# A two-layer graph network on one core: the second pass over the edges is pipelined one group deeper

## The chip, the cores and the metric

The program runs on one core of one Trainium2 chip. The metric is the device time of one execution in microseconds (us); several executions are timed and the median is taken. One more execution is profiled, and every row shown here is from that one.

## The reference

There are 3125 nodes with 128 features and 103,125 directed edges (`src`, `dst`), sorted by destination. A first layer is a transformer convolution with softmax attention over each node's edges, two layer norms and a feed-forward block. A second layer, which this change is about, makes a message for every edge out of the sender's features, the edge's direction and weights that a small network computes from the edge's length, and sums the messages by receiver:

```python
    emb = _radial_embedding(edge_length)                 # 8 values per edge
    h = jax.nn.silu(emb @ mlp_w0 + mlp_b0)               # first layer, 64 wide
    h = jax.nn.silu(h @ mlp_w1 + mlp_b1)                 # second layer, 64 wide
    w = (h @ mlp_w2 + mlp_b2).reshape(-1, 4, MUL)        # edge weights, 4 x 32
    ss = xs[senders]                                     # gathered rows
    vv = xv[senders]
    m0 = w[:, 0] * ss
    m1 = w[:, 1][:, :, None] * ss[:, :, None] * Y1[:, None, :]
    m2 = w[:, 2][:, :, None] * vv
    m3 = w[:, 3] * (jnp.einsum('emc,ec->em', vv, Y1) / SQ3)
    mid_s = jnp.concatenate([m0, m3], axis=1)
    mid_v = jnp.concatenate([m1, m2], axis=1)
    msg_s = jax.ops.segment_sum(mid_s, receivers, num_segments=num_nodes)
    msg_v = jax.ops.segment_sum(mid_v, receivers, num_segments=num_nodes)
```

Two small products, a residual and a last layer norm end the computation.

## The kernel before

The edges are cut into tiles of 128 (an edge per partition), and four tiles make a group of 512 edges, "quad" in the code: `NQ` = 202 groups. The kernel goes over them twice, once for attention (first pass) and once for the second layer (second pass, from about 1380 us to 2403 us); between the passes and behind the second one stand dense stages over the nodes. Each engine's program is written out by hand, and engines are kept in step by semaphores alone; nothing is reordered by a scheduler.

For each group q of the second pass there are these steps:

- GpSimd (POOL) issues four indirect DMAs, line 346, which gather the senders' rows from the table `up_tab` into one of `RING` = 16 slots of `upr` (in the tensor `rows`). From the 16th group on it first waits on `g_used`, until VectorE (DVE) has used the group that held the slot.
- SyncE (SP) loads the 8 x 512 embeddings of two groups, a unit, into `embb` (two slots).
- TensorE (PE) computes the hidden layers of a unit (`hidden1`, line 540, and `hidden2`, line 546, each with a silu by ScalarE (ACT), lines 718 and 724), and for each group the edge weights into PSUM (`edge_weights`, lines 553 and 556). They have two PSUM banks, so they wait on `w_used`, which DVE raises near the end of its work on group q-2.
- ACT makes the group's one-hot matrices `hot2` (`one_hots`, lines 601 and 604), two slots.
- DVE makes the messages `MA` and `MB` (two slots) in eight operations, lines 1027 to 1048; the first needs only the gathered rows, the second needs the edge weights.
- PE multiplies messages by one-hots (`sum_quad`, line 567), eight products into the banks 4 to 7, which two groups share in turn. Since DVE's sums are read from there, `sum_quad(q)` waits until the sums of group q-2 are added.
- DVE adds the four sums of a group into the accumulator `acc` at the group's columns (`add2`, line 1012), each addition waiting for the one before it. In the kernel before, the additions of group q-1 stand between the operations of group q. The columns come from registers that `bases` loads.

In the trace the buffer numbers are left out: `hots` stands for all that lies in that tensor (`MA`, `MB`, `h1s`, `h2s`, `embb`, `vy`, `ub`, `tb`), and `hotT` for the one-hots of the second pass. A matmul on f32 shows as two records, so that the eight products of line 567 are 16 records.

## Time and profile before

| | |
|---|---|
| median of 3 runs | 2441.38 us (2437.64 to 2453.65) |
| the profiled execution | 2447.44 us |
| its span, first to last instruction | 2445.6 us |
| mean granted TensorE clock, share of 2.4 GHz | 0.898 |
| busy: PE / DVE / POOL / ACT | 79% / 68% / 64% / 49% |

The busy shares are means over both passes and the dense stages, which have different limits. What a change in the second pass is worth has to be read from that pass alone.

### The profile page before, as it was taken

How to read it: one execution, taken by the hardware profiler on the slowest of the kernel's cores; microseconds unless marked ns; L12 is line 12 of the kernel's file. 1: busy time of each engine (PE TensorE's matmuls, PEld its weight loads, DVE VectorE, ACT ScalarE, POOL GpSimd, SP SyncE). 2: the span in 40 equal slices, each digit the busy share in tenths (PEclk: the TensorE clock that was granted, in tenths of full speed). 3: DMA queues.
4: the chain of work that ended last, by engine and by line, in shares of the span. 5: the costliest groups of instructions: out<-in, count | busy, mean ns of one | idle time of the engine just before them, and what ended most of it. 6: DMA issues, size and time to landing. Idle time of an engine off the chain costs nothing.

```text
span 2445.6 us, 42938 instructions
## 1 busy us (share of the span) xinstructions
PE 1923.1 (79%) x12714; PEld 1574.1 (64%) x12714; DVE 1651.1 (68%) x4388; ACT 1191.6 (49%) x2929; POOL 1565.3 (64%) x1621
## 2 busy tenths in 40 slices
PE   4027787777777777767799899899898989889898
PEld 3027777766777766666665666666666766667666
DVE  4117777777777777777642377777777777777774
ACT  2045555566556655555233354454445444545451
POOL 4605777777777777777000377777777777777770
PEclk8557988899888999999988799999999999999996
DMA  8944555555555555555000222222222222222221
GB/s 263 109 115 137 159 155 154 155 159 158 153 155 156 161 155 156 154 153 143 2 0 1 52 57 57 57 57 57 57 57 57 57 57 57 57 57 57 57 56 33
DMA packets 202188, 241.25 MB, mean 99 GB/s; under 512 B 42235, under 2 KB 159100, under 8 KB 201446
## 3 DMA queue, kind: packets, MB, share of 16 engines
q0 software_dynamic: 64640, 158.96, 24.6%
q1 hardware_dynamic: 137318, 79.55, 12.1%
q8 instruction: 104, 1.70, 0.3%
q14 instruction: 126, 1.03, 0.1%
HBM read 226.40 MB, written 11.94 MB: 97 GB/s over the span
## 4 chain that ended last, share of the span: by engine, by line
POOL 47%; issue 22%; PE 17%; DVE 6%; ACT 5%; DMA 2%; SPq 0%; DVEq 0%; POOLq 0%; ACTq 0%
POOL rows L346 31%; POOL rows L333 16%; PE ps L397 4%; PE ps L388 3%; PE ps L379 2%; ACT hots L601 2%; DVE acc L849 2%; PE ps L497 2%; PE ps L488 1%; PE ps L518 1%; ACT hots L604 1%; PE ps L479 1%; PE ps L513 1%; ACT exb L625 1%; DMA rows<-kv_tab,src_col 1%
## 5 line engine op out<-in xcount | busy, mean ns | idle before, releaser
L333 POOL DMA_INDIRECT rows<-kv_tab,src_col x808 | 794.6, 983 | 364.2 <-issue 267.3
L346 POOL DMA_INDIRECT rows<-up_tab,src_col x808 | 764.9, 947 | 391.7 <-issue 245.9
L567 PE MATMUL ps<-hotT,hots 128*128 128x128 f32 x3232 | 452.1, 298 | 92.9 <-DVE hots L1048 92.7
L567 PEld LDWEIGHTS ps<-hotT,hots 128*128 128x128 f32 x3232 | 411.7, 207 | 128.0 <-DVE hots L1048 121.4
L849 DVE TENSOR_TENSOR acc<-acc,ps 128x256 f32 x808 | 335.4, 415 | 212.0 <-PE ps L397 187.2
L397 PE MATMUL ps<-hots,msg 128*128 128x128 f32 x1616 | 338.0, 293 | 8.3 <-DVE msg L834 7.9
L388 PE MATMUL ps<-qwin,hotT 128*128 128x128 f32 x1616 | 251.0, 307 | 116.6 <-issue 95.8
L1012 DVE TENSOR_TENSOR acc<-acc,ps 128x256 f32 x808 | 332.7, 412 | 8.1 <-PE ps L567 6.6
L397 PE MATMUL ps<-hots,exb 128*128 128x128 f32 x1616 | 330.3, 288 | 0.0
L388 PEld LDWEIGHTS ps<-qwin,hotT 128*128 128x128 f32 x1616 | 231.9, 221 | 119.0 <-issue 106.4
L618 ACT COPY hotT<-ps 128x512 f32<-128x512 f32 x202 | 117.8, 583 | 374.2 <-PE ps L379 360.2
L1027 DVE TENSOR_TENSOR hots<-rows,yvec 128x384 f32<-128x384 f32 x202 | 114.7, 568 | 246.8 <-DMA rows<-up_tab,src_col 246.8
L397 PEld LDWEIGHTS ps<-hots,msg 128*128 128x128 f32 x1616 | 268.6, 209 | 13.3 <-DVE msg L834 11.6
L397 PEld LDWEIGHTS ps<-hots,exb 128*128 128x128 f32 x1616 | 264.5, 206 | 0.0
L601 ACT ACTIVATE hotT<-consts,nrel 128x128 f32<-128x128 f32 x808 | 255.6, 389 | 5.5 <-PE ps L567 5.5
L601 ACT ACTIVATE hots<-consts,nrel 128x128 f32<-128x128 f32 x808 | 257.8, 392 | 0.0
L556 PEld LDWEIGHTS ps<-weights,hots 64*128 64x128 f32 x1616 | 197.2, 189 | 88.0 <-issue 88.0
L819 DVE TENSOR_TENSOR work<-ps,rows 128x512 f32<-128x512 f32 x202 | 139.4, 690 | 155.8 <-PE ps L388 109.2
L556 PE MATMUL ps<-weights,hots 64*128 64x128 f32 x1616 | 236.1, 287 | 0.0
L379 PE MATMUL ps<-consts,hots 128*128 128x128 f32 x808 | 144.4, 307 | 90.2 <-ACT hots L604 89.2
L718 ACT ACTIVATE hots<-ps,vecs 128x512 f32<-128x512 f32 x101 | 69.4, 687 | 249.9 <-PE ps L540 249.9
L724 ACT ACTIVATE hots<-ps,vecs 128x512 f32<-128x512 f32 x101 | 69.4, 687 | 248.5 <-PE ps L546 248.5
(140 smaller groups left out, 2494.1 us busy)
## 6 DMA issues: line engine op xcount, KB each, us to landing
qwin<-q_tab SPq DMA_DIRECT2D x808, 64.0 KB
rows<-kv_tab,src_col POOLq DMA_INDIRECT x808
rows<-up_tab,src_col POOLq DMA_INDIRECT x808, 2.5
acc<-r_far SPq DMA_DIRECT2D x16, 202.0 KB
emb_rows<-acc SPq DMA_DIRECT2D x16, 202.0 KB
hots<-emb_rows SPq DMA_DIRECT2D x202, 16.0 KB
kv_tab<-rows SPq DMA_DIRECT2D x12, 256.0 KB, 2.8
dst_lanes<-in_dst_lanes SPq DMA_DIRECT2D x26, 65.0 KB
```

The costliest lines, as they stand in the source:

```text
L333: nc.gpsimd.indirect_dma_start(kvr[:, q % RING, k, :], None, kv_tab, bass.IndirectOffsetOnAxis(src_col[:, t:t + 1].bitcast(U32), 0)).then_ ...
L346: nc.gpsimd.indirect_dma_start(upr[:, q % RING, k, :], None, up_tab, bass.IndirectOffsetOnAxis(src_col[:, t:t + 1].bitcast(U32), 0)).then_ ...
L379: mm = pe.transpose(ps[:, 0, k * P:(k + 1) * P], hot_of[:, q % HOTS, k, :], ident)
L388: mm = pe.matmul(ps[:, 1 + q % 2, k * P:(k + 1) * P], hotT[:, q % 2, k, :], qwin[:, q % 4, k, :], start=True, stop=True)
L397: mm = pe.matmul(ps[:, 4 + 2 * (j % 2) + k // 2, (2 * (k % 2) + m) * P:(2 * (k % 2) + m + 1) * P], left[:, j % 2, k, :], hot_of[:, j % HOT ...
L556: mm = pe.matmul(ps[:, 2 + q % 2, k * P:(k + 1) * P], h2s[64 * half:64 * half + 64, u, k * P:(k + 1) * P], weights[64 * half:64 * half + 6 ...
L567: mm = pe.matmul(ps[:, 4 + 2 * (q % 2) + k // 2, (2 * (k % 2) + m) * P:(2 * (k % 2) + m + 1) * P], left[:, q % 2, k, :], hot2[:, q % 2, k, ...
L601: op = nc.scalar.activation(to[:, k, :], iota, ACT.Square, bias=nrel[:, q * QT + k:q * QT + k + 1])
L618: nc.scalar.copy(hotT[:, q % 2].rearrange("p t e -> p (t e)"), ps[:, 0, :]).then_inc(hotT_ready, 1)
L819: v.tensor_tensor(work[:, q % 2, :].rearrange("p (t f) -> p t f", t=QT), ps[:, 1 + q % 2, :].rearrange("p (t f) -> p t f", t=QT), kvr[:, q ...
L849: v.tensor_tensor(to, to, ps[:, 4 + 2 * (j % 2) + k // 2, (k % 2) * 256:(k % 2) * 256 + 256] .rearrange("p (m f) -> p m f", m=2), ALU.add) ...
L1012: v.tensor_tensor(to, to, ps[:, 4 + 2 * (q % 2) + k // 2, (k % 2) * 256:(k % 2) * 256 + 256] .rearrange("p (m f) -> p m f", m=2), ALU.add) ...
```

## The change

Nothing is added to or taken from the arithmetic of any engine. What changes is how far each engine runs ahead in the second pass, and how many slots there are for it.

- `MA`, `MB`, `h2s` and `embb` get three slots instead of two; `hot2` gets four, in a free part of `rows` instead of `hotT`. The ring of 16 gather slots stays.
- SP loads embeddings three units deep; its wait on `h1_mm` is a unit looser.
- PE computes the hidden layers of unit n two units ahead instead of one, and stands the edge weights of group q+1 ahead of the sums of group q-1.
- ACT makes the one-hots of group q+1 before the silu of the unit two ahead, and waits only for the sums of group q-3.
- DVE adds the sums of group q-2 between the operations of group q, and those of the last two groups behind the loop.

TensorE's order in mid-pass, before: `L567` are the sums, `L540` and `L546` the hidden layers, `L553` and `L556` the edge weights. The sums shown first are of group q-1, behind the edge weights of group q.

```order
L540 MATMUL ps<-hots,weights 128x512 [waits h1_sb,e_in0]
L553 MATMUL ps<-b2rep,ones 128x512 [waits w_used,h2_sb]
L556 MATMUL ps<-weights,hots 128x128 x4
L567 MATMUL ps<-hotT,hots 128x128 [waits acc2_step,hot2_ready,msgs_ready]
L567 MATMUL ps<-hotT,hots 128x128 x7
L546 MATMUL ps<-hots,weights 128x512 [waits h2_sb,h1_sb]
L553 MATMUL ps<-b2rep,ones 128x512 [waits w_used,h2_sb]
L556 MATMUL ps<-weights,hots 128x128 x4
```

The same stretch now:

```order
L553 MATMUL ps<-b2rep,ones 128x512 [waits w_used,h2_sb]
L556 MATMUL ps<-weights,hots 128x128 x4
L540 MATMUL ps<-hots,weights 128x512 [waits h1_sb,e_in2]
L567 MATMUL ps<-rows,hots 128x128 [waits acc2_step,hot2_ready,msgs_ready]
L567 MATMUL ps<-rows,hots 128x128 x7
L553 MATMUL ps<-b2rep,ones 128x512 [waits w_used,h2_sb]
L556 MATMUL ps<-weights,hots 128x128 x4
L546 MATMUL ps<-hots,weights 128x512 [waits h2_sb,h1_sb]
```

The rows are the same and two have changed places: a hidden layer now stands behind the edge weights, which belong to a group further ahead. The order does not tell the group numbers; the diff does.

The only rows of DVE that stand in another place are at the two ends of the pass. Its last ones before: the last addition of group 200, and then the registers (`TENSOR_LOAD`) and the four additions of the last group, 201 (an `ISA` row carries the waits of the addition behind it).

```order
L1012 ISA [waits acc2_step]
L1012 TENSOR_TENSOR acc<-acc,ps 128x2x128
L809 TENSOR_LOAD base_i
L1012 ISA [waits acc2_step,sum2_ready]
L1012 TENSOR_TENSOR acc<-acc,ps 128x2x128
L1012 ISA [waits acc2_step]
L1012 TENSOR_TENSOR acc<-acc,ps 128x2x128
L1012 ISA [waits acc2_step,sum2_ready]
L1012 TENSOR_TENSOR acc<-acc,ps 128x2x128
L1012 ISA [waits acc2_step]
L1012 TENSOR_TENSOR acc<-acc,ps 128x2x128
```

And now (the lines have moved by 11); the first addition is one of group 199:

```order
L1023 ISA [waits acc2_step]
L1023 TENSOR_TENSOR acc<-acc,ps 128x2x128
L820 TENSOR_LOAD base_i
L1023 ISA [waits acc2_step,sum2_ready]
L1023 TENSOR_TENSOR acc<-acc,ps 128x2x128
L1023 ISA [waits acc2_step]
L1023 TENSOR_TENSOR acc<-acc,ps 128x2x128
L1023 ISA [waits acc2_step,sum2_ready]
L1023 TENSOR_TENSOR acc<-acc,ps 128x2x128
L1023 ISA [waits acc2_step]
L1023 TENSOR_TENSOR acc<-acc,ps 128x2x128
L820 TENSOR_LOAD base_i
```

Behind the second `TENSOR_LOAD` the four additions of group 201 follow. Behind the last message operation of the loop there are now nine additions where there were five.

The diff, with the reservations that only change a slot number left out:

```diff
-        MA = hotf[:, 0:2 * QC].rearrange("p (b t f) -> p b t f", b=2, t=QT)
-        MB = hotf[:, 2 * QC:4 * QC].rearrange("p (b t f) -> p b t f", b=2, t=QT)
-        h1s = hotf[:, 4 * QC:6 * QC].rearrange("p (b n) -> p b n", b=2)
-        h2s = hotf[:, 6 * QC:8 * QC].rearrange("p (b n) -> p b n", b=2)
-        embb = hotf[:, 8 * QC:10 * QC].rearrange("p (b n) -> p b n", b=2)
-        vy = hotf[:, 10 * QC:10 * QC + 2 * 384].rearrange("p (b t f) -> p b t f", b=2, t=QT)
-        ub = hotf[:, 12 * QC:12 * QC + 256].rearrange("p (b t f) -> p b t f", b=2, t=QT)
-        tb = hotf[:, 13 * QC:13 * QC + 512].rearrange("p (b t f) -> p b t f", b=4, t=QT)
-        hot2 = hotT[:]
+        MA = hotf[:, 0:3 * QC].rearrange("p (b t f) -> p b t f", b=3, t=QT)
+        MB = hotf[:, 3 * QC:6 * QC].rearrange("p (b t f) -> p b t f", b=3, t=QT)
+        h1s = hotf[:, 6 * QC:8 * QC].rearrange("p (b n) -> p b n", b=2)
+        h2s = hotf[:, 8 * QC:11 * QC].rearrange("p (b n) -> p b n", b=3)
+        embb = hotf[:, 11 * QC:14 * QC].rearrange("p (b n) -> p b n", b=3)
+        vy = hotf[:, 14 * QC:14 * QC + 2 * 384].rearrange("p (b t f) -> p b t f", b=2, t=QT)
+        ub = hotf[:, 15 * QC + 256:16 * QC].rearrange("p (b t f) -> p b t f", b=2, t=QT)
+        tb = hotf[:, 16 * QC:17 * QC].rearrange("p (b t f) -> p b t f", b=4, t=QT)
+        hot2 = rowsf[:, RING * QC:(RING + 4) * QC].rearrange("p (b t f) -> p b t f", b=4, t=QT)
...
-                if n >= 2:
-                    sp.wait_ge(h1_mm, n - 1)
+                if n >= 3:
+                    sp.wait_ge(h1_mm, n - 2)
...
@@ -549,7 +549,7 @@
                 pe.wait_ge(h2_sb, q // 2 + 1)
                 if q >= 2:
                     pe.wait_ge(w_used, q - 1)
-                half, u = q % 2, (q // 2) % 2
+                half, u = q % 2, (q // 2) % 3
...
             hidden1(0)
             hidden2(0)
-            for n in range(NQ // 2):
-                ahead = n + 1 < NQ // 2
-                if ahead:
-                    hidden1(n + 1)
-                edge_weights(2 * n)
-                if n:
-                    sum_quad(2 * n - 1)
-                if ahead:
-                    hidden2(n + 1)
-                edge_weights(2 * n + 1)
-                sum_quad(2 * n)
-            sum_quad(NQ - 1)
+            hidden1(1)
+            hidden2(1)
+            edge_weights(0)
+            for q in range(NQ + 1):
+                if q + 1 < NQ:
+                    edge_weights(q + 1)
+                n = q // 2 + 2
+                if n < NQ // 2:
+                    if q % 2 == 0:
+                        hidden1(n)
+                    else:
+                        hidden2(n)
+                if q:
+                    sum_quad(q - 1)
 
...
             def silu2(n):
                 act.wait_ge(h2_mm, n + 1)
-                if n >= 2:
-                    act.wait_ge(w_mm, 2 * n - 2)
-                nc.scalar.activation(h2s[:, n % 2, :], ps[:, 1, :], ACT.Silu, bias=vec(V_MB1)).then_inc(h2_sb, 1)
+                if n >= 3:
+                    act.wait_ge(w_mm, 2 * n - 4)
+                nc.scalar.activation(h2s[:, n % 3, :], ps[:, 1, :], ACT.Silu, bias=vec(V_MB1)).then_inc(h2_sb, 1)
+
+            def make_hots2(q):
+                if q >= 4:
+                    act.wait_ge(sum2_ready, QT * (q - 3))
+                one_hots(q, hot2[:, q % 4], square2_ready, hot2_ready)
 
             silu1(0)
             silu2(0)
-            for n in range(NQ // 2):
-                for half, silu in enumerate((silu1, silu2)):
-                    q = 2 * n + half
-                    if n + 1 < NQ // 2:
-                        silu(n + 1)
-                    if q >= 2:
-                        act.wait_ge(sum2_ready, QT * (q - 1))
-                    one_hots(q, hot2[:, q % 2], square2_ready, hot2_ready)
+            silu1(1)
+            silu2(1)
+            make_hots2(0)
+            for q in range(NQ):
+                if q + 1 < NQ:
+                    make_hots2(q + 1)
+                n = q // 2 + 2
+                if n < NQ // 2:
+                    if q % 2 == 0:
+                        silu1(n)
+                    else:
+                        silu2(n)
             layer_norm(3)
...
             for q in range(NQ):
-                b = q % 2
-                if q:
-                    base = bases(q - 1)
+                b, b3 = q % 2, q % 3
+                if q >= 2:
+                    base = bases(q - 2)
...
                 dve.wait_ge(vy_ready, q + 1)
                 v.tensor_tensor(tb[:, 2 * b], vyb[:, :, 0], vyb[:, :, 1], ALU.add).then_inc(t1_ready, 1)
-                if q:
-                    add2(q - 1, 0, base)
                 if q >= 2:
-                    dve.wait_ge(sum2_ready, QT * (q - 1))
-                v.tensor_tensor(MA[:, b, :, 0:32], w[:, :, 0:32], ss, ALU.mult)
+                    add2(q - 2, 0, base)
+                if q >= 3:
+                    dve.wait_ge(sum2_ready, QT * (q - 2))
+                v.tensor_tensor(MA[:, b3, :, 0:32], w[:, :, 0:32], ss, ALU.mult)
                 dve.wait_ge(t1_ready, q + 1)
                 v.tensor_tensor(tb[:, 2 * b + 1], tb[:, 2 * b], vyb[:, :, 2], ALU.add).then_inc(t2_ready, 1)
-                if q:
-                    add2(q - 1, 1, base)
...
-                if q:
-                    add2(q - 1, 3, base)
-            base = bases(NQ - 1)
-            for k in range(QT):
-                add2(NQ - 1, k, base)
+                if q >= 2:
+                    add2(q - 2, 3, base)
+            for q in (NQ - 2, NQ - 1):
+                base = bases(q)
+                for k in range(QT):
+                    add2(q, k, base)
```

## Rows read from the trace of the kernel before

**Rows 1.** Costliest groups: busy us, mean ns, idle before.

```profile
L346 POOL DMA_INDIRECT rows<-up_tab,src_col x808 | 764.9, 947 | 391.7 <-issue 245.9
```

**Rows 2.** The chain that ended last, from 1300 us on, by line.

```profile
by line: POOL rows L346 66.6%; issue 21.6%; PE ps L497 2.8%; PE ps L488 1.8%; PE ps L479 1.4%; PE ps L518 0.7%; DMA up_tab<-work 0.7%; PE ps L592 0.6%; PE ps L593 0.5%; PE ps L513 0.5%; DMA rows<-up_tab,src_col 0.4%; DVE rows L997 0.3%; PE 
```

**Rows 3.** Gathers of the second pass: durations in ns, idle before.

```profile
L346 POOL DMA_INDIRECT rows<-up_tab,src_col x808: 940/944/1325, 1380.2 to 2390.1; - x162
...
  issue: 245.9, 807
```

**Rows 4.** Waits, 1340 to 2400 us: total us, times, longest.

```profile
ACT hots L718 <- PE ps L540: 249.9, 101, 4.8
...
DVE hots L1027 <- DMA rows<-up_tab,src_col: 246.8, 197, 18.1
...
PE ps L567 <- DVE hots L1048: 92.7, 146, 2.2
...
DVE acc L1012 <- PE ps L567: 5.9, 7, 1.9
```

**Rows 5.** Stretches: busy us by engine, TensorE clock, DMA share, GB/s.

```profile
1500.00:1600.00 100.00, 88.78 (x542) 64.62 (x541) 76.30 (x240) 49.67 (x122) 75.62 (x81) 0.98 0.23 56
1600.00:1700.00 100.00, 92.70 (x540) 69.17 (x539) 76.37 (x240) 49.27 (x121) 75.70 (x80) 0.93 0.22 57
2386.70:2407.20 20.50, 17.15 (x61) 13.10 (x60) 10.01 (x29) 1.91 (x5) 3.40 (x4) 0.50 0.11 16
2407.20:2424.30 17.10, 16.57 (x54) 7.94 (x52) 7.98 (x13) 5.02 (x8) 0.00 (x0) 1.00 0.00 0
2424.30:2441.40 17.10, 16.43 (x77) 16.47 (x78) 3.78 (x12) 1.98 (x8) 0.00 (x0) 0.50 0.14 53
```

**Rows 6.** Mid-pass in order of time: start us, us, engine, line.

```profile
2000.70 2.05 PE L567 MATMUL ps<-hotT,hots 128*128 128x128 f32 x16 [0.61 <-DVE hots L1048]
2000.89 0.94 POOL L346 DMA_INDIRECT rows<-up_tab,src_col  x1 [0.30 <-issue]
...
2002.27 0.56 DVE L1027 TENSOR_TENSOR hots<-rows,yvec 128x384 f32<-128x384 f32 x1 [1.28 <-DMA rows<-up_tab,src_col]
...
2003.65 0.38 PE L553 MATMUL ps<-b2rep,ones 3*128 3x512 bf16 x1
...
2003.95 1.16 PE L556 MATMUL ps<-weights,hots 64*128 64x128 f32 x8
```

**Rows 7.** Order of time at the end of the pass.

```profile
2390.07 0.94 POOL L346 DMA_INDIRECT rows<-up_tab,src_col  x1 [0.30 <-issue]
...
2394.19 0.56 DVE L1027 TENSOR_TENSOR hots<-rows,yvec 128x384 f32<-128x384 f32 x1 [2.77 <-DMA rows<-up_tab,src_col]
...
2397.12 0.55 DVE L1048 TENSOR_TENSOR hots<-hots,yvec 128x384 f32<-128x384 f32 x1
2397.59 0.42 DVE L1012 TENSOR_TENSOR acc<-acc,ps 128x256 f32 x1
...
2397.73 3.79 PE L567 MATMUL ps<-hotT,hots 128*128 128x128 f32 x16 [2.18 <-DVE hots L1048]
2399.94 0.97 DVE L1012 TENSOR_TENSOR acc<-acc,ps 128x256 f32 x2 [1.94 <-PE ps L567]
2401.65 0.98 DVE L1012 TENSOR_TENSOR acc<-acc,ps 128x256 f32 x2 [0.73 <-PE ps L567]
...
2402.68 2.07 PE L592 MATMUL ps<-acc,weights 128*128 128x512 f32 x2 [1.17 <-DVE acc L1012]
```

**Rows 8.** Order of time at the start of the pass.

```profile
1386.58 0.56 DVE L1027 TENSOR_TENSOR hots<-rows,yvec 128x384 f32<-128x384 f32 x1 [18.06 <-DMA rows<-up_tab,src_col]
...
1387.53 0.63 PE L553 MATMUL ps<-b2rep,ones 3*128 3x512 bf16 x1
...
1390.20 0.29 DVE L1029 TENSOR_TENSOR hots<-ps,rows 128x128 f32<-128x128 f32 x1 [3.06 <-PE ps L556]
```

**Rows 9.** Gathers of the first pass: durations in ns.

```profile
L333 POOL DMA_INDIRECT rows<-kv_tab,src_col x808: 940/946/2615, 27.3 to 1158.3; - x162
```

24 lines of the change are left out of this document (13 added, 11 removed).

## The prediction

> **What bounds the kernel now.** I began with the chain of work that ended last, because the second pass is the only part that changes. From 1300 us on its head is one line, the gathers of line 346, with "issue" behind it [rows 2]. "Issue" there means that GpSimd waited for nothing the profile shows and simply took its time between two instructions. The gather line itself says the same: 808 gathers, 940 ns at least and 944 in the median, and 245.9 us of issue in 807 gaps, 0.305 us each [rows 3]. So a gather comes every 0.947 + 0.305 = 1.252 us [rows 1, 3]. Counted from the first start to the last, (2390.1 - 1380.2) / 807 is 1.251 us, which makes 5.01 us for a group of four [rows 3]. The two agree, so nothing else holds the gathers up: between the first and the last there is no wait for `g_used`, that is, the ring of 16 slots was never full.
>
> Next come the waits of the others in that stretch, to see whether anyone holds GpSimd indirectly. VectorE waits 246.8 us for gathered rows, 197 of 202 times. It waits for TensorE's sums 7 times in the whole pass, 5.9 us together. TensorE waits 92.7 us for VectorE's last message operation (line 1048), and ScalarE waits for TensorE [rows 4]. These waits are links of one chain whose head is the gather: each engine has time left. In 100 us of mid-pass TensorE is busy 88.78, VectorE 76.30 and ScalarE 49.67 us [rows 5]; for a group of 5.01 us that is 4.44, 3.82 and 2.49 us. TensorE is the nearest to the limit, with 0.57 us to spare at a clock of 0.98.
>
> **The change part by part.** The sum is made against the profiled execution, 2447.44 us with 1.8 us outside its span of 2445.6. That one lies 6.1 us over the median of 2441.38, and the three timed runs lie 16 us apart.
>
> *The gathers, 1010 us.* No instruction of GpSimd is added, removed or moved; its only wait in the loop is on `g_used`, which was never late. Change: 0. It could be better by at most what gathers take over their shortest time, 764.9 - 808 x 0.940 = 5.4 us [rows 1, 3], and nothing in the change acts on that.
>
> *Edge weights ahead of the sums.* TensorE does the same matmuls in another order. Before, it stands in mid-pass at line 567 for 0.61 us until VectorE's line 1048 is done, and the next edge weights start at 2003.65, behind the sums and a hidden layer [rows 6]. Now it does 0.38 + 1.16 us of edge weights [rows 6] as soon as `w_used` comes, which is one VectorE operation (0.55 us, [rows 7]) before the messages are ready. The wait at line 567 goes, since 1.54 us of edge weights cover that operation and the addition behind it (0.42 us, [rows 7]), for which the sums now wait too: `sum_quad(q-1)` needs the additions of group q-3, and these end at the very end of VectorE's turn q-1. In its place comes a wait of the edge weights for `w_used`, of 5.01 - 4.44 = 0.57 us a group at most, some 90 to 115 us over the pass. Behind that wait the next hidden layer and the sums are queued on TensorE, and VectorE needs both only a turn later. Change: 0, and the cover is the slack before the next gather, 1.28 us of VectorE a group [rows 6].
>
> *Is the new loop shorter than a group?* VectorE's turn q needs edge weights and sums of TensorE's iteration q-1, and iteration q+1 needs turn q. Two groups thus cost one iteration and one turn, 4.44 + 3.82 = 8.26 us, 4.1 a group, under 5.01. The old loop (sums of a group, additions, messages, sums of the next) held too, since VectorE waited for sums only 7 times [rows 4]. Neither is what limits.
>
> *One-hots and hidden layers ahead.* ScalarE has 5.01 - 2.49 = 2.5 us free a group; its 249.9 us at line 718 [rows 4] move to other places. SP issues the same 202 loads, three units deep; it has no other work in the pass, and its queue is not GpSimd's. Change: 0.
>
> *The start of the pass.* TensorE now does `hidden2(1)`, with the silu it needs, before the first edge weights. Before, VectorE waited from the first rows (1386.58) until 1390.20 for them [rows 8]. `hidden2(1)` is 128x512, as line 592 is at the low clock, 1.0 us a record and two records [rows 7], so I put 2 us, and 4 us with the silu. VectorE starts that much later. The cover is the ring: GpSimd has to stop only if VectorE is about 15 groups, 75 us, behind. VectorE then needs 3.82 us for a group that arrives each 5.01, and has caught up after some four groups. Change: 0, and 4 us if it had to be paid.
>
> *The end of the pass.* Here the order counts, since everything behind the last gather is on the path. The last rows land at 2394.19, the last message is made at 2397.67, the sums run 2397.73 to 2401.52 and the last two additions end at 2402.63 [rows 7]. None of these steps is moved, but the four additions of group 200 now stand behind the last message instead of in the turn of group 201. Four additions take 0.97 + 0.98 = 1.95 us [rows 7], from about 2398.0 to 2400.0. Before, VectorE was idle there, 1.94 us, until the first two sums [rows 7]. So they lie beside the sums' matmuls, and the last pair waits for TensorE until 2401.65 as before. Change: 0 at this low clock. At the high one, where the sums take 2.05 us instead of 3.79 [rows 6, 7], eight additions take 3.9 us and up to 1.95 us shows. The turn of group 201 itself stays as long, as it adds group 199 instead. I take +0.5 us, with -1 and +2 as ends.
>
> Sum: 2447.44 + 0.5 in the profiled execution; from the median, 2441.38 + 0.5, so **2442 us**.
>
> **The rivals.** *The clock of the tail, faster.* Behind the last gather the time hangs on TensorE's clock: it stood at 0.50 (1.2 GHz) from 2386.7 to 2407.2 and again from 2424.3 to 2441.4, and at 1.00 in between [rows 5]. The first fall came when TensorE had begun to have pauses before each group of sums, 2.18 us before the last one [rows 7]. If the closed waits kept the clock up, the low time behind 2397.7, 9.5 + 17.1 us, would shrink at most to half: -13 us, 2429 us. Against it: the pauses at the end come from the last gather, and the hidden layers, which filled some of them, now end two units earlier. The same mechanism turned round, 17.1 us at the low clock instead of the high, is at most +17 us, and I put +8, 2450 us.
>
> The Trainium skill (TensorE: Matmul & The Clock Gate, "A second HAM failure mode: psum-queue depth-cycling") says that short idle times between groups of matmuls, as banks are handed round, let the clock oscillate, which speaks for a gain beyond the waits themselves. By that rule the whole pass would show 1.00; the trace has such dips, 0.98 and 0.93 in two stretches [rows 5], but the gathers pace the pass, so that only the tail can turn it into time.
>
> *TensorE falls below the pace, slower.* A group costs TensorE 4.44 us. At the low clock the sums take 3.79 / 2.05 = 1.85 times as long [rows 6, 7], so a group costs about 8.2. It keeps pace with 5.01 us while the low clock has less than 24% of the time, a mean of 0.88. If the new places of the pauses brought the pass to a mean of 0.85, a group would cost 5.15 us and the pass 202 x 0.14 = 29 us more, 2471 us. For it: the first half of the pass already varies between 0.98 and 0.93. Against it: at the low clock TensorE is busy without a pause, and in every dip so far the clock came back.
>
> *GpSimd is held up by VectorE, slower.* In the first pass single gathers took up to 2615 ns with a median of 946 [rows 9], so a gather can be stretched; in the second the longest is 1325 [rows 3]. If VectorE's operations, now at other moments, stretched one gather of each group by 1.325 - 0.944 us, that is 202 x 0.38 = 77 us, 2518 us. Against it: VectorE ran at 76% of that time beside gathers, and the median lies 4 ns over the minimum.
>
> The Trainium skill (SBUF — State Buffer, "SBUF: two separate sides") says that VectorE's two-port operations lock GpSimd out while it writes the descriptors of its own DMAs. By it the order of VectorE's work could matter for the gathers; the spread of 940 to 944 ns in [rows 3] shows no such lock for these operations, f32 with two inputs.
>
> *The change does nothing of what it says* would give 2441 as well; the written-out order shows that it does it.
>
> **How the numbers follow.** Forecast (paced by gathers, tail within a few us): 0.78. Tail at a kinder clock, about 2430: 0.08. Tail at a worse one, about 2450: 0.08. TensorE below the pace, 2471: 0.03. Gathers stretched: 0.02. Something that shortens the gathers: 0.01. What a measurement of this kernel can tell from no change is about 1%, 24 us; both tail cases lie within it. So faster 0.01, same 0.94, slower 0.05. The range is that of the forecast, the runs' own spread (2437.64 to 2453.65) moved by -1 to +2, and widened below for part of the kinder tail: 2433 to 2453 us.
>
> **What would show it.** Right: line 346 again with 808 gathers, a median of 944 ns and 246 us of issue; VectorE's wait for gathered rows within 230 to 250 us; TensorE's wait at the sums gone and one of some 100 us at the edge weights, on `w_used`; nine additions behind VectorE's last message. Wrong: a wait of GpSimd on `g_used`, TensorE at 100% of mid-pass, VectorE waiting for sums or edge weights, or a gather median other than 944.

## The result, and the profile of the changed kernel

The changed kernel takes 2498.15 us, median of ten runs from 2469.70 to 2513.87, against 2445.50 us for ten runs of the kernel before beside it (2437.64 to 2453.65). The ratio is 1.0192, with an interval of 1.0159 to 1.0225: slower, by 1.6 to 2.3%. (Ratios are taken over whole sets of runs, with a 95% interval, and can differ by some 0.2% from the quotient of two medians.) The profiled execution took 2507.92 us, 0.4% above that median; its mean granted clock over the whole kernel, 0.824, is the lowest of this kernel's executions, but none of them is over 0.848, and none of the kernel before in the four sets below is under 0.885, so the lower clock is in all of them. Its span is 2506.1 us, and all differences below are made against the profiled execution of before (2447.44, span 2445.6).

The page of the changed kernel, parts 1, 2, 4 and 5 (in part 2 the second pass begins in the 23rd of the 40 digits):

```profile
PE 2102.5 (84%) x12714; PEld 1725.2 (69%) x12714; DVE 1661.5 (66%) x4388; ACT 1191.6 (48%) x2929; POOL 1584.5 (63%) x1621
...
PE   5037777777778777777898999999999999999998
...
PEclk7558998988988888998888777787787787778778
...
PE 67%; issue 10%; DVE 8%; ACT 7%; POOL 4%; DMA 1%; DVEq 1%; SPq 1%; ACTq 0%
...
L346 POOL DMA_INDIRECT rows<-up_tab,src_col x808 | 790.0, 978 | 385.4 <-issue 241.7
```

TensorE is at 9 tenths or more in every slice that lies wholly in the second pass, and the clock it was granted is 7 or 8 tenths there. It has the same 12714 matmuls as before. VectorE, ScalarE and GpSimd do the same number of operations as before too, within the few records that a trace can lack, so nothing was added. What changed is who ends last. The chain of work that ended last, from 1300 us on, by line:

```profile
by line: PE ps L567 39.7%; PE ps L556 21.5%; PE ps L546 12.5%; PE ps L540 9.0%; PE ps L553 6.2%; PE ps L497 2.2%; PE ps L488 1.5%; PE ps L479 1.3%; PE ps L518 0.8%; PE ps L513 0.7%; DVE acc L1023 0.6%; DMA up_tab<-work 0.6%; PE ps L594 0.5%
```

Before, 66.6% of this chain was the gather line and 21.6% its issue time [rows 2]. Now the gather line is not in it. The five lines of TensorE's loop make 88.9%: the sums (567), the edge weights (553 and 556) and the hidden layers (540 and 546). The reason is in the stretches, first 100 us of mid-pass, then nearly the whole pass; the second fence has the same stretch of the kernel before.

```profile
1500.00:1600.00 100.00, 100.00 (x508) 75.11 (x507) 72.83 (x226) 45.55 (x110) 76.27 (x78) 0.80 0.22 55
1400.00:2380.00 980.00, 980.00 (x4974) 736.83 (x4974) 713.50 (x2208) 456.72 (x1106) 747.16 (x765) 0.80 0.22 55
```

```profile
1400.00:2380.00 980.00, 891.26 (x5316) 657.97 (x5315) 752.83 (x2360) 488.15 (x1182) 741.30 (x783) 0.96 0.22 57
```

TensorE has no idle time at all, where it had 11.2 us in 100 before [rows 5], and yet it does fewer matmuls in the same time, 4974 instead of 5316, as its granted clock fell from 0.96 to 0.80. Of its two levels, 1.2 and 2.4 GHz, it was on the lower one for some 40% of the pass. The order of time shows both levels. First TensorE at the low one, then, some 15 us later, at the high one:

```profile
1906.87 0.60 PE L553 MATMUL ps<-b2rep,ones 3*128 3x512 bf16 x1
1907.40 2.07 PE L556 MATMUL ps<-weights,hots 64*128 64x128 f32 x8
1909.40 2.07 PE L546 MATMUL ps<-hots,weights 128*128 128x512 f32 x2
1911.27 3.62 PE L567 MATMUL ps<-rows,hots 128*128 128x128 f32 x16
1914.82 0.47 PE L553 MATMUL ps<-b2rep,ones 3*128 3x512 bf16 x1
...
1923.59 0.39 PE L553 MATMUL ps<-b2rep,ones 3*128 3x512 bf16 x1
1923.90 1.16 PE L556 MATMUL ps<-weights,hots 64*128 64x128 f32 x8
1924.99 1.12 PE L540 MATMUL ps<-hots,weights 16*128 16x512 f32 x2
1926.04 2.05 PE L567 MATMUL ps<-rows,hots 128*128 128x128 f32 x16
1928.02 0.38 PE L553 MATMUL ps<-b2rep,ones 3*128 3x512 bf16 x1
...
1932.27 0.39 PE L553 MATMUL ps<-b2rep,ones 3*128 3x512 bf16 x1
```

A group is from one line 553 to the next: 7.95 us at the low clock (with a second hidden layer, line 546), 4.43 us with a first hidden layer and 4.25 with a second at the high one, 4.34 in the mean. No row has a wait behind it. With 40% of the time at the low clock a group takes 1 / (0.6/4.34 + 0.4/7.95) = 5.30 us. Over the pass it is the same number: from the first edge weights (1387.98) to the end of the last sums (2460.79 + 2.02) are 1074.8 us for 202 groups, 5.32 us each. The same stretch of the kernel before took 1014.0 us (1387.53 to 2401.52, [rows 7, 8]), 5.02 us each, which is the 5.01 of the gathers. So TensorE has become the slower of the two, by 0.30 us a group, 61 us in 202.

The waits between 1340 and 2460 us (total us, times, longest) say who stands behind it:

```profile
ACT hots L726 <- PE ps L546: 328.4, 101, 5.2
DVE acc L1023 <- PE ps L567: 257.9, 197, 3.3
...
DVE hots L1040 <- PE ps L556: 31.3, 45, 6.0
DVE hots L1038 <- DMA rows<-up_tab,src_col: 18.2, 1, 18.2
```

VectorE (lines 1023, 1038, 1040 and 1052 were 1012, 1027, 1029 and 1041) waited 197 times for gathered rows before [rows 4]; now it waits for them once, at the very first, and 197 times for sums, 257.9 us. The wait of line 567 for line 1048 (now 1059), 92.7 us [rows 4], is gone from the matmuls, but no wait at the edge weights took its place. The gathers themselves:

```profile
L346 POOL DMA_INDIRECT rows<-up_tab,src_col x808: 940/944/1337, 1377.6 to 2412.6; - x162
...
  issue: 241.7, 793
...
  DVE hots L1052: 4.3, 14
```

Line 1052 frees the slots of the ring (`g_used`). The 14 gaps put down to it are 0.3 us each, as long as the 793 others, so GpSimd lost nothing to a full ring. The gathers' median is the 944 ns of before [rows 3], but their sum rose from 764.9 to 790.0 us. This cost nothing, since TensorE was later than GpSimd anyway: the ring let GpSimd run ahead of its consumers by some 45 us, as the end of the pass shows:

```profile
2412.64 0.94 POOL L346 DMA_INDIRECT rows<-up_tab,src_col  x1 [0.30 <-issue]
...
2459.77 0.55 DVE L1059 TENSOR_TENSOR hots<-hots,yvec 128x384 f32<-128x384 f32 x1
...
2460.79 2.02 PE L567 MATMUL ps<-rows,hots 128*128 128x128 f32 x16 [1.39 <-DVE acc L1023]
2460.84 0.98 DVE L1023 TENSOR_TENSOR acc<-acc,ps 128x256 f32 x2 [0.20 <-DVE acc L1023]
...
2464.37 0.98 DVE L1023 TENSOR_TENSOR acc<-acc,ps 128x256 f32 x2 [0.20 <-DVE acc L1023]
2465.40 1.12 PE L594 MATMUL ps<-acc,weights 128*128 128x512 f32 x2 [2.59 <-DVE acc L1023]
```

Before, the first matmul behind the pass stood 12.6 us after the start of the last gather (2390.07 to 2402.68, [rows 7]); now it stands 52.8 us after it. The pass, from its first gather to that matmul, took 2402.68 - 1380.18 = 1022.5 us and takes 2465.40 - 1377.64 = 1087.8. The 65.3 us between them are the 60.8 of the slower groups (1074.8 - 1014.0), 3.0 at the start (next rows: the first edge weights came 10.3 us behind the first gather instead of 7.35, [rows 3, 8]) and 1.4 behind the last sums. The first gather came 2.5 us earlier and what lies behind the pass took 40.7 instead of 42.9 us, so that the span grew by 60.5.

```profile
1384.08 0.56 DVE L1038 TENSOR_TENSOR hots<-rows,yvec 128x384 f32<-128x384 f32 x1 [18.21 <-DMA rows<-up_tab,src_col]
...
1387.98 0.60 PE L553 MATMUL ps<-b2rep,ones 3*128 3x512 bf16 x1
...
1390.63 0.29 DVE L1040 TENSOR_TENSOR hots<-ps,rows 128x128 f32<-128x128 f32 x1 [5.99 <-PE ps L556]
```

### The profile page after: what moved, and what is told of

Read it like the earlier page. It is cut to its first block, busy times and chain, and to the rows that moved or that the text cites. A ratio compares the mean times of both kernels' runs of the same rounds, so it can differ in the third digit from the quotient of the medians.

```text
span 2506.1 us, 42937 instructions
## 1 busy us (share of the span) xinstructions
PE 2102.5 (84%) x12714; PEld 1725.2 (69%) x12714; DVE 1661.5 (66%) x4388; ACT 1191.6 (48%) x2929; POOL 1584.5 (63%) x1621
## 4 chain that ended last, share of the span: by engine, by line
PE 67%; issue 10%; DVE 8%; ACT 7%; POOL 4%; DMA 1%; DVEq 1%; SPq 1%; ACTq 0%
PE ps L567 19%; PE ps L556 10%; PE ps L397 7%; PE ps L546 6%; PE ps L388 5%; POOL rows L333 4%; PE ps L540 4%; PE ps L379 4%; PE ps L553 3%; DVE acc L860 3%; ACT hots L603 3%; PE ps L497 1%; ACT hots L606 1%; ACT exb L627 1%; PE ps L488 1%
## 5 line engine op out<-in xcount | busy, mean ns | idle before, releaser
L346 POOL DMA_INDIRECT rows<-up_tab,src_col x808 | 790.0, 978 | 385.4 <-issue 241.7
L567 PEld LDWEIGHTS ps<-rows,hots 128*128 128x128 f32 x3232 | 489.4, 235 | 148.0 <-issue 89.0
L567 PE MATMUL ps<-rows,hots 128*128 128x128 f32 x3232 | 510.9, 324 | 1.4 <-DVE acc L1023 1.4
L388 PE MATMUL ps<-qwin,hotT 128*128 128x128 f32 x1616 | 259.9, 314 | 113.8 <-issue 93.0
L397 PE MATMUL ps<-hots,msg 128*128 128x128 f32 x1616 | 348.2, 301 | 8.6 <-DVE msg L845 7.9
L397 PEld LDWEIGHTS ps<-hots,msg 128*128 128x128 f32 x1616 | 278.8, 216 | 14.6 <-DVE msg L845 12.5
L556 PE MATMUL ps<-weights,hots 64*128 64x128 f32 x1616 | 275.5, 319 | 0.0
L556 PEld LDWEIGHTS ps<-weights,hots 64*128 64x128 f32 x1616 | 232.1, 218 | 57.3 <-issue 57.3
L603 ACT ACTIVATE hots<-consts,nrel 128x128 f32<-128x128 f32 x808 | 257.9, 392 | 0.0
L603 ACT ACTIVATE rows<-consts,nrel 128x128 f32<-128x128 f32 x808 | 255.5, 389 | 2.4 <-PE ps L567 2.4
L379 PEld LDWEIGHTS ps<-consts,hots 128*128 128x128 f32 x808 | 101.4, 156 | 106.4 <-ACT hots L606 104.0
```

Of the source, the lines that this page charges most:

```text
L346: nc.gpsimd.indirect_dma_start(upr[:, q % RING, k, :], None, up_tab, bass.IndirectOffsetOnAxis(src_col[:, t:t + 1].bitcast(U32), 0)).then_ ...
L379: mm = pe.transpose(ps[:, 0, k * P:(k + 1) * P], hot_of[:, q % HOTS, k, :], ident)
L388: mm = pe.matmul(ps[:, 1 + q % 2, k * P:(k + 1) * P], hotT[:, q % 2, k, :], qwin[:, q % 4, k, :], start=True, stop=True)
L397: mm = pe.matmul(ps[:, 4 + 2 * (j % 2) + k // 2, (2 * (k % 2) + m) * P:(2 * (k % 2) + m + 1) * P], left[:, j % 2, k, :], hot_of[:, j % HOT ...
L556: mm = pe.matmul(ps[:, 2 + q % 2, k * P:(k + 1) * P], h2s[64 * half:64 * half + 64, u, k * P:(k + 1) * P], weights[64 * half:64 * half + 6 ...
L567: mm = pe.matmul(ps[:, 4 + 2 * (q % 2) + k // 2, (2 * (k % 2) + m) * P:(2 * (k % 2) + m + 1) * P], left[:, q % 3, k, :], hot2[:, q % 4, k, ...
```

## The experiments

The question was why the granted clock falls, and which part of the change does it. Times are medians; "ratio" is to runs of the kernel before on the same chip, whose medians were 2447.14, 2445.46, 2443.78 and 2454.65 us in the four sets. The mid-pass rows of each set are from the stretch 1400 to 2380 us (1400 to 2100 where gathers are left out). "Time at the low clock" is added up over the clock that each record of TensorE between 1430 and 2370 us carries: 75 us in the kernel before, 375 us in the changed one.

**Which part of the change?** `adds_later` is the kernel before with the additions alone moved a group later (messages in three slots). `pe_ahead` has TensorE's new order alone, with the silus that go with it; one-hots are as before, and the additions of group q-1 still stand inside VectorE's turn q. `no_pe_ahead` is the changed kernel with TensorE's loop and the silus put back, one-hots and additions left as changed. `before_unpaced` leaves out three of four gathers of the kernel before, so that nothing paces TensorE from outside.

```diff
 adds_later, against before
-                if q:
-                    base = bases(q - 1)
+                if q >= 2:
+                    base = bases(q - 2)
 pe_ahead, against before: the loop below, two one-hot slots
-            for n in range(NQ // 2):
...
+            for q in range(NQ + 1):
+                if q + 1 < NQ:
+                    edge_weights(q + 1)
...
 before_unpaced, against before
-                for k in range(QT):
+                for k in range(1):
-                dve.wait_ge(g_in[q % RING], 16 * QT * (q // RING + 1))
+                dve.wait_ge(g_in[q % RING], 16 * (q // RING + 1))
```

> The kernel before with one part alone: VectorE adds the sums of group q-2 in turn q and MA and MB have three slots; TensorE's and ScalarE's order is that of before. Theory 'order' (the clock falls because edge weights and hidden layers stand further ahead on TensorE): time as before, 2445 us, clock in the pass 0.95 to 0.97. Theory 'adds' (the clock falls because the additions no longer stand between messages and the next sums, so that TensorE's wait comes at another place): slower, 2490 us, clock near 0.80. Theory 'start' (TensorE never catches up after its longer start): as before, the start is unchanged.

> The kernel before with the other part: edge weights a group ahead, hidden layers two units ahead, three slots for embeddings and second hidden layers; additions a group behind and one-hots as before. Theory 'order': slower, 2490 us, clock in the pass near 0.80. Theory 'adds': as before, 2445 us. Theory 'start': slower, about 2490 us.

> The changed kernel with TensorE's order (and the silus') put back: additions a group later and one-hots a group ahead stay. Theory 'order' and theory 'start': back to 2445 us with a clock near 0.96. Theory 'adds': stays at 2490 us, clock near 0.80.

> The kernel before with three of the four gathers of each group left out in the second pass (their rows keep what was in the buffer), so that gathers come every 1.25 us a group and TensorE or VectorE paces the pass. Theory 'saturation' (a TensorE without pauses is what brings the clock down, whatever the order): clock near 0.80 in the pass, about 5.1 us a group, total about 2440 to 2480 us. If the order decides: the clock stays over 0.95 and the pass takes 4.3 to 4.5 us a group, total about 2310 us.

Measured: `adds_later` 2442.16 us, ratio 0.9983 (0.9951 to 1.0015). `no_pe_ahead` 2445.47 us, 0.9981 (0.9952 to 1.0009). Both are the kernel before again. `pe_ahead` 2928.19 us, 1.2005 (1.1937 to 1.2073). `before_unpaced` 2303.12 us, 0.9414 (0.9374 to 0.9454). Mid-pass of `pe_ahead` and of `before_unpaced`:

```profile
1400.00:2380.00 980.00, 832.59 (x3573) 623.60 (x3573) 509.10 (x1589) 342.99 (x793) 565.31 (x574) 0.72 0.16 41
```

```profile
1400.00:2100.00 700.00, 700.00 (x4400) 518.06 (x4400) 621.91 (x1956) 404.11 (x978) 158.51 (x163) 1.00 0.08 20
```

The loss comes with TensorE's order and goes with it. One-hots ahead and additions later cost nothing. The last row is the important one: with the old order TensorE ran 700 us without any idle time at a clock of 1.00, at 700 / (4400 / 27 matmuls a group) = 4.30 us a group. So the idea that a TensorE without pauses is what lowers the clock falls. The Trainium skill (TensorE: Matmul & The Clock Gate, "What's actually happening") says that the clock follows how busy the array has been recently; by the busy share alone the changed kernel's 100% should have had the better clock than the 91% of before, and it had the worse one, 0.80 against 0.96.

`pe_ahead` shows what the later additions are for. In order of time:

```profile
2003.00 3.78 PE L567 MATMUL ps<-hotT,hots 128*128 128x128 f32 x16
...
2005.21 0.42 DVE L1018 TENSOR_TENSOR acc<-acc,ps 128x256 f32 x1 [3.63 <-PE ps L567]
...
2007.10 0.94 POOL L346 DMA_INDIRECT rows<-up_tab,src_col  x1 [2.60 <-DVE hots L1047]
...
2007.68 0.58 PE L553 MATMUL ps<-b2rep,ones 3*128 3x512 bf16 x1 [0.90 <-DVE hots L1052]
```

With edge weights ahead, the sums of group q-1 end late, VectorE's turn q waits for them (3.63 us here), the next edge weights wait for that turn, and the ring fills up. The waits run round in a circle, which moving the additions opens.

**Which piece of TensorE's order, and is it the clock?** `hidden_behind` is the kernel before with nothing but each hidden layer moved behind the edge weights beside it. `hidden_first` is the changed kernel with the hidden layer ahead of the edge weights in each iteration. `wide_hidden1` is the changed kernel with the first hidden layer over all 128 rows of the array instead of 16; the other 112 rows of the weights hold zeros, so the product is the same. `after_unpaced` leaves out three of four gathers of the changed kernel.

```diff
 hidden_behind, against before
+                edge_weights(2 * n)
                 if ahead:
                     hidden1(n + 1)
-                edge_weights(2 * n)
...
+                edge_weights(2 * n + 1)
                 if ahead:
                     hidden2(n + 1)
-                edge_weights(2 * n + 1)
 hidden_first, against after
-                if q + 1 < NQ:
-                    edge_weights(q + 1)
...
+                if q + 1 < NQ:
+                    edge_weights(q + 1)
                 if q:
                     sum_quad(q - 1)
 wide_hidden1, against after
-                pe.matmul(ps[:, 0, :], weights[0:2 * NB, W_M0:W_M0 + P], embb[0:2 * NB, n % 3, :], start=True, stop=True).then_inc(h1_mm, 1)
+                pe.matmul(ps[:, 0, :], weights[:, W_M0:W_M0 + P], embb[:, n % 3, :], start=True, stop=True).then_inc(h1_mm, 1)
```

> The changed kernel with one swap on TensorE: in each iteration the hidden layer stands ahead of the edge weights, as in the kernel before, and not between edge weights and sums; the depth (two units, a group) stays. Theory 'place' (the clock falls because hidden layer and edge weights stand so that the stretch without sums ends in the hidden layer): back to about 2445 us, clock in the pass over 0.93. Theory 'start' (the longer start leaves TensorE behind and it never recovers): stays near 2495 us. Theory 'depth' (running further ahead is what does it): stays near 2495 us.

> The kernel before with the reverse swap alone: hidden layer behind the edge weights, one unit ahead as before. Theory 'place': slower, 2480 to 2500 us, clock in the pass near 0.80. Theories 'start' and 'depth': as before, 2445 us.

> The changed kernel with the first hidden layer's product taken over all 128 rows of the array instead of 16 (the added weights are zeros, the added rows of the embeddings are what the buffer holds, so the result is the same and so is the number of columns and the time of a matmul at a given clock). Theory 'rows' (the falls come because this product uses few rows beside the edge weights with 64): clock back over 0.93 and about 2445 us. If only idle time or the place counts: stays near 2495 us.

> The changed kernel with three of four gathers of each group left out, as in the run of the kernel before. If the clock of 0.80 belongs to this order and not to the pace: about 5.1 to 5.2 us a group, clock 0.80, total 2470 to 2500 us, against 2303 us for the kernel before. If the gathers' pace is needed for the falls: about 2310 us.

Measured: `hidden_behind` 2512.11 us, ratio 1.0241 (1.0194 to 1.0287). `hidden_first` 2446.86 us, 0.9990 (0.9965 to 1.0015). `wide_hidden1` 2445.46 us, 0.9997 (0.9967 to 1.0028). `after_unpaced` 2501.76 us, 1.0223 (1.0169 to 1.0278). Mid-pass of the four, in that order:

```profile
1400.00:2380.00 980.00, 980.00 (x4945) 738.25 (x4943) 712.40 (x2199) 454.01 (x1098) 746.24 (x768) 0.80 0.22 55
```

```profile
1400.00:2380.00 980.00, 911.51 (x5297) 672.68 (x5296) 748.23 (x2348) 491.67 (x1190) 742.03 (x782) 0.94 0.22 57
```

```profile
1400.00:2380.00 980.00, 875.47 (x5320) 674.11 (x5318) 751.01 (x2359) 487.33 (x1180) 741.99 (x782) 0.96 0.22 57
```

```profile
1400.00:2100.00 700.00, 700.00 (x3554) 525.92 (x3554) 507.48 (x1576) 327.44 (x794) 129.46 (x134) 0.80 0.07 17
```

One swap in the old loop gives the whole loss (382 us at the low clock, against 375 in the changed kernel), and the same swap taken back in the changed loop takes it away, with edge weights, sums and additions all as changed. So neither the depth of the pipeline nor the group's delay does it, but that the hidden layers stand between the edge weights (64 of 128 rows of the array) and the sums (all 128), where they stood between sums and edge weights before. `wide_hidden1` leaves that order alone, and its matmul takes what it took, 1.12 us for the two records. Only the rows in use differ, and the clock comes back to 0.96, 68 us at the low level, and with it the time. Over the whole kernel its ten executions had mean granted clocks of 0.894 to 0.910, against 0.824 to 0.848 of the changed kernel. With the clock up, the waits are those that the prediction had written down:

```profile
DVE hots L1038 <- DMA rows<-up_tab,src_col: 245.9, 179, 18.0
...
PE ps L553 <- DVE hots L1057: 104.3, 116, 2.5
```

These are totals, times and longest between 1340 and 2400 us. Line 1057 is the operation that raises `w_used`. `after_unpaced` says that gathers have no part: with a quarter of them the changed kernel is as slow as with all.

**Length or rows?** To the old order a second, short product was added ahead of each first hidden layer, 128 columns, once over 16 rows (`longer_narrow`) and once over 128 rows (`longer_wide`). The first hidden layer itself stays on 16 rows in both; the expectation of `longer_wide` says that it was widened too, but the kernel that ran widened the added product alone. `before_wide` is the kernel before with the first hidden layer over 128 rows, `pe_ahead_wide` the same done to `pe_ahead`.

```diff
 longer_narrow, against before
+                pe.matmul(ps[:, 0, 0:P], weights[0:2 * NB, W_M0:W_M0 + P], embb[0:2 * NB, n % 2, 0:P], start=True, stop=True)
 longer_wide, against before
+                pe.matmul(ps[:, 0, 0:P], weights[:, W_M0:W_M0 + P], embb[:, n % 2, 0:P], start=True, stop=True)
 before_wide, against before
-                pe.matmul(ps[:, 0, :], weights[0:2 * NB, W_M0:W_M0 + P], embb[0:2 * NB, n % 2, :], start=True, stop=True).then_inc(h1_mm, 1)
+                pe.matmul(ps[:, 0, :], weights[:, W_M0:W_M0 + P], embb[:, n % 2, :], start=True, stop=True).then_inc(h1_mm, 1)
```

> The kernel before with its order, and one more small product ahead of each first hidden layer: its first 128 columns once more, over the same 16 rows, overwritten by the full product (0.2 us of TensorE a unit at 2.4 GHz, where a group has 0.6 us to spare). If the clock is decided by how much work on few rows stands together, and the changed order only lengthened that a little: slower, clock in the pass below 0.90, 2460 to 2520 us. If only the order matters: 2445 us and a clock near 0.96.

> The same with both the extra product and the first hidden layer over 128 rows (zeros in the added weights). Theory 'rows': as before or better, 2440 to 2445 us, clock 0.95 or more, though TensorE does the same extra columns. If the extra time on TensorE is what costs in the run beside it: as slow as that one.

> The kernel before with the first hidden layer over 128 rows and nothing else. Theory 'rows': the short falls of the clock in mid-pass become rarer (a mean of 0.97 or more instead of 0.96), the time stays at 2445 us since gathers pace the pass.

> The kernel of 2928 us (TensorE's part of the change alone, additions a group behind as before) with the first hidden layer over 128 rows. It tells its two costs apart: the chain weights, hidden layer, sums, additions through both engines at full clock, 1.4 + 0.9 + 0.7 us of TensorE and 2.9 us of VectorE, about 6.0 us a group or 1210 us for the pass, 2630 to 2680 us in all if the clock comes back to over 0.9; 2900 us if the clock stays at 0.73 because of TensorE's waits.

Measured: `longer_narrow` 2452.22 us, ratio 1.0025 (0.9997 to 1.0053), 109 us at the low clock. `longer_wide` 2444.34 us, 1.0002 (0.9974 to 1.0031), 61 us. `before_wide` 2446.25 us, 1.0004 (0.9963 to 1.0044), 14 us. `pe_ahead_wide` 2832.99 us, 1.1614 (1.1544 to 1.1684). Mid-pass of `before_wide` and `pe_ahead_wide`:

```profile
1400.00:2380.00 980.00, 853.74 (x5313) 622.84 (x5313) 750.83 (x2357) 487.71 (x1182) 741.62 (x783) 0.99 0.23 57
```

```profile
1400.00:2380.00 980.00, 832.07 (x3807) 663.58 (x3807) 545.07 (x1692) 365.44 (x847) 611.16 (x618) 0.76 0.18 45
```

Of the kernel before, the wide product removes nearly all of the low clock, 14 us for 75. TensorE is then busy 853.74 instead of 891.26 us, and the time does not move, as the gathers pace it: a measured case of a gain that goes nowhere. The two `longer` kernels differ in nothing but the rows of the added product: 109 us at the low clock with 16, 61 us with 128, against 75 without it. Their mean granted clocks over the whole kernel, ten executions each, do not overlap, 0.879 to 0.888 and 0.891 to 0.906. So the added product lowers the clock when it is narrow and does not when it is wide, but neither costs time beyond the interval. `pe_ahead_wide` missed its expectation: the clock only rose from 0.72 to 0.76. There TensorE waits for VectorE in each group, 148 us of idle time in 980, and the low clock has that cause as well. What the clock has to do with the 1.20 of `pe_ahead` was therefore not separated from its circle of waits.

**One layer or both, and does the new order cost anything at the high clock?** What stayed open after these was whether one of the two layers does it, whether more low-row work in the old order does it without any gathers, and what the changed order is worth when its clock is held up.

```diff
 first_behind, against before: only the first swap of hidden_behind
 second_behind, against before: only the second swap of hidden_behind
 after_unpaced_wide, against after: after_unpaced with the line of wide_hidden1
 narrow_unpaced, against before: before_unpaced with the line of longer_narrow
```

> The kernel before with only the first hidden layer (16 rows) behind the edge weights, the second one ahead of them as before. If the place of the product on few rows is the whole cause: about 2500 us, clock in the pass near 0.80, like the swap of both. If both have to move: 2445 us.

> The kernel before with only the second hidden layer (128 rows) behind the edge weights. If the place of the product on few rows is the whole cause: 2445 us, clock near 0.96. If a hidden layer of either kind between edge weights and sums is enough: slower, 2470 to 2510 us.

> The changed kernel with three of four gathers left out and the first hidden layer over 128 rows. If nothing but the clock made the changed order slow: clock 1.00, 4.3 us a group, about 2305 us in all, as the kernel before with so few gathers, against 2502 us.

> The kernel before, in its order, with three of four gathers left out and the 128 extra columns on 16 rows ahead of each first hidden layer. If a little more work on few rows is enough to bring the clock down once TensorE has no pauses: 0.80 to 0.85 and 2450 to 2500 us. If the order itself is needed: clock 1.00 and 2303 us plus 0.1 us a group, about 2325 us.

Measured: `first_behind` 2460.66 us, ratio 1.0041 (1.0012 to 1.0070). `second_behind` 2457.21 us, 1.0000 (0.9969 to 1.0030). `after_unpaced_wide` 2294.60 us, 0.9350 (0.9296 to 0.9405). `narrow_unpaced` 2405.39 us, 0.9802 (0.9744 to 0.9859). Mid-pass in that order:

```profile
1400.00:2380.00 980.00, 942.22 (x5239) 696.89 (x5238) 750.42 (x2326) 481.13 (x1164) 745.23 (x771) 0.90 0.21 56
```

```profile
1400.00:2380.00 980.00, 915.40 (x5268) 678.51 (x5267) 749.76 (x2340) 484.35 (x1172) 743.45 (x777) 0.93 0.22 56
```

```profile
1400.00:2100.00 700.00, 700.00 (x4458) 543.79 (x4457) 629.49 (x1980) 411.25 (x996) 166.25 (x172) 1.00 0.08 21
```

```profile
1400.00:2100.00 700.00, 700.00 (x4069) 529.96 (x4069) 564.15 (x1742) 361.10 (x875) 143.72 (x147) 0.91 0.07 18
```

Each swap alone lowers the clock, to 0.90 (191 us at the low level) and 0.93 (126 us), and costs 0.4% and nothing, since TensorE then still keeps pace with the gathers. Both together give 0.80 (382 us). I had expected one of the two to carry the loss; that was wrong. The excess over the 75 us of before is 116, 51 and 307 us, so the two do not simply add up, and why is not settled. `narrow_unpaced` shows that the place is not the only thing: in the old order, without pacing, a further 128 columns over 16 rows per two groups bring the clock from 1.00 to 0.91 and the time from 2303.12 to 2405.39 us. That lies between the times that the two theories had expected, so it bears out neither in size. The same with the added product over 128 rows was not run. `after_unpaced_wide` closes the account: with its clock at 1.00 the changed loop does 4458 matmuls in 700 us against 4400 in the old one, so the order itself costs nothing.

What is shown, then: the loss is the clock; the clock falls with the new place of the hidden layers, where each of them alone gives a part of the fall and only both together a loss of 2%; and it hangs on the first of them standing on 16 of the array's 128 rows. What stays open is by what rule the chip decides on a fall, and so why the one place is tolerated and the other not. Open too is what about the 128 rows counts: a wide product also loads weights into 128 rows and reads 112 more rows of old values from the buffer, and no run separates these. Nor was line 553, on 3 rows, ever widened. No version with all its gathers beat the kernel before beyond its interval. `wide_hidden1`, `before_wide`, `adds_later` and `no_pe_ahead` all have ratios with 1 in their interval, as the prediction's own bound, the gathers, would have it.

## Why the prediction was wrong

*What bounds the kernel now.* Right for the kernel before. `adds_later`, `no_pe_ahead`, `hidden_first` and `wide_hidden1` change much beside the gathers and stay within 0.2% of its time, and with three of four gathers gone it falls to 0.9414.

*Edge weights ahead of the sums: the step that failed.* It said "TensorE does the same matmuls in another order", took over the 4.44 us a group that [rows 5] give at a clock of 0.98, and wrote "Change: 0". At the high clock the same matmuls did cost the same, 4.34 us a group against 4.30 in `before_unpaced`; at the low one they cost 7.95. But the share of the levels was treated as a property of the work, and it turned out to be one of its order: 0.80 for 0.96, 5.32 us a group where the gathers' 5.01 had been the pace, 61 us over the pass. With it fell what was built on it: the predicted wait at the edge weights for `w_used`, "some 90 to 115 us", never came, since TensorE had no slack to wait with. The wait at line 567 did go as foreseen. The clock is all that this step had wrong: in `wide_hidden1`, the same order with the clock at 0.96, the wait for `w_used` is there, 104.3 us in 116 times, VectorE waits 245.9 us for gathered rows and GpSimd has 245.9 us of issue, as the prediction's signs of being right have it. In the changed kernel itself two of its signs of being wrong stood: TensorE at 100% of mid-pass, and VectorE waiting for sums.

*The rival that happened.* "TensorE falls below the pace" named the mechanism, and its arithmetic was near. It put the low clock's group at 8.2 us (measured 7.95) and the point from which it decides at a mean of 0.88. With 4.34 and 7.95 us the point is where 5.01 is reached, at 29% low time, a mean of 0.85: `first_behind` at 0.90 lost 0.4%, the changed kernel at 0.80 lost 1.9%. Its reason against itself was "in every dip so far the clock came back". It came back here too; the share of the time is what counts, and the new pass falls again and again. That sentence, and the chance of 0.03 that rested on it, were the misjudgment: the rows for it (0.98, 0.93) already showed that the clock varied in a TensorE with no change of its work, and the order of low-row matmuls, which the change moved, was not asked about at all. The range ended at 2453 us and had no part of this case in it. (By its own words its upper end should have been 2453.65 + 2, 2456 us; that changes nothing.)

*The weighed rule on short idle times.* The trace disagrees with what the prediction made of it. The waits of the sums closed, and the clock got worse, 0.80 for 0.96. The Trainium skill (TensorE: Matmul & The Clock Gate, "A second HAM failure mode: psum-queue depth-cycling") tells of short idle times as one cause of an oscillating clock; here it oscillated without any.

*The start of the pass.* Right. VectorE's first use of edge weights came 13.0 us behind the first gather (1377.64 to 1390.63) instead of 10.0 [rows 8], 3 us where I had put 4. The cover that it counted on was the gathers' lead; as TensorE now ends last, the 3 us are paid.

*The end of the pass.* The eight additions stand behind the last message as described, from 2460.84 to 2465.35. Their cover, the slow sums, was at the high clock here, so that part of them shows, as the prediction said for that case. The first matmul behind the pass stands 4.6 us behind the start of the last sums instead of 4.95 [rows 7], so the term is -0.3 us, within its ends of -1 and +2. That is two things that nearly cancel: the sums are 1.8 us shorter (2.02 for 3.79), and 1.4 us more of additions stands behind them.

*Gathers and the third rival.* The median was right. "Nothing in the change acts on that" was not: their sum grew by 25.1 us, which was hidden behind TensorE. The rival's mechanism is real, then, at a third of its 77 us. Where the gathers pace again, in `wide_hidden1`, the growth is nearly gone with the new timing (28 gathers over 960 ns), so it costs nothing there either; what it would cost in a pass that the gathers pace was not measured. The prediction saw no lock in [rows 3], but looked at the shortest and the median alone; 14 gathers over 960 ns were there.

*One-hots and hidden layers ahead.* Right at 0 as for how far ahead they run: `no_pe_ahead` has the one-hots ahead at a ratio of 0.9981, and `hidden_first` the hidden layers two units ahead at 0.9990. What cost was the place of the hidden layers behind the edge weights, which this part did not weigh.

## What to carry to other kernels

When a change reorders matmuls on a TensorE that has little slack, work out the group at both clock levels and the share of the low level at which it becomes the bound, and take the clock itself as an unknown; the share read from the old order does not carry over. Matmuls that use few of the array's rows are the first suspects, and widening one with zeros is a cheap test, as it took no more time here. If edge work is put ahead of the sums, the additions that consume the sums have to go later with it, or the two wait for each other in a circle.

## What the runs showed of the hardware

The granted clock can fall in a TensorE that never pauses. With 700 us of unbroken work it was 1.00 (`before_unpaced`), 0.91 (`narrow_unpaced`) and 0.80 (`after_unpaced`), for nearly the same matmuls.

A product over 16 rows and one over 128 rows take the same time, 1.12 us for 128x512 f32 in two records, but not the same clock around them: 375 us at the low level became 68, and 75 became 14.

Gathers were stretched beside VectorE's operations in the new timing. Counted over the records of the second pass, 141 of 808 took more than 960 ns, against 14 before and 113 in `hidden_behind`; in `wide_hidden1` it was 28 and in `adds_later` 10. One of them, with the operation of VectorE (line 1038, two inputs in SBUF, f32) that ran across its end:

```profile
1929.43 1.33 POOL L346 DMA_INDIRECT rows<-up_tab,src_col  x1 [0.30 <-issue]
...
1930.19 0.56 DVE L1038 TENSOR_TENSOR hots<-rows,yvec 128x384 f32<-128x384 f32 x1
```

The two end together, at 1930.76 and 1930.75. In the changed kernel it depends on when VectorE's operation begins, and that accounts for 140 of the 141. In all 55 gathers in which line 1038 began 410 to 769 ns behind the gather's start, the gather ended 11 to 22 ns behind that operation. In the 48 in which it began 843 to 924 ns behind it and ran across the end, the gather took its usual time. In 69 others line 1038 was already running when the gather began, and the last 16 met line 1052 (one input in PSUM, one the gathered rows), begun 403 to 490 ns behind their start. Before, line 1038 (then 1027) began when rows landed, in half of the turns 32 to 117 ns behind the start of a gather; in the changed kernel it began within 300 ns of a start 54 times, and the longest of these gathers took 961 ns. Now its turns drift against GpSimd's.

This is no rule yet. The operation of line 1059 has the same form, type and size as line 1038, and of the 62 gathers in which it began 402 to 763 ns behind the start, none was longer than 960 ns, so two inputs in SBUF are not the whole condition. And six gathers of the kernel before met line 1027 at such a moment without being stretched. No experiment moved one of these operations alone.
